# Delta rule in another order: three decay buffers, norms by products with ones, waits by head

**Profiler page.** One profiled execution on the slowest core, in us unless ns is written; L12 is line 12 of the kernel. 1 busy time (PEld: TensorE's weight loads), 2 busy tenths in 40 slices (PEclk: granted clock), 3 DMA queues, 4 the chain that ended last, 5 costly groups with the idle time before them and its releaser, 6 DMA issues. The chain is left out here.

```text
span 1013.9 us, 22945 instructions; the slowest of 8 cores (992.4 to 1013.9 us)
## 1 busy us (share of the span) xinstructions
PE 848.3 (84%) x9259; PEld 618.9 (61%) x9259; DVE 551.5 (54%) x1248; ACT 436.8 (43%) x1194; POOL 385.9 (38%) x343
## 2 busy tenths in 40 slices
PE   6665888977889779897787779568998999997998
PEld 4234766656766567675687655345555666666787
DVE  5856764767847677377762233349874233333311
ACT  2543462544736447353562231128882433333111
POOL 0548470496705867049771110176401000000122
PEclk9797887987979888798877898789998999997999
DMA  4156903058130681304619023135900025000560
GB/s 131 73 136 156 211 12 84 0 168 206 44 78 1 174 209 29 83 1 126 174 45 312 9 68 113 58 86 123 262 31 1 0 73 194 1 1 1 122 209 33
DMA packets 57049, 97.24 MB, mean 96 GB/s; under 512 B 8112, under 2 KB 24272, under 8 KB 56784
## 3 DMA queue, kind: packets, MB, share of 16 engines
q1 hardware_dynamic: 56288, 94.46, 34.7%
q0 software_dynamic: 384, 1.05, 0.3%
q10 hardware_dynamic: 272, 0.26, 0.1%
HBM read 89.58 MB, written 7.62 MB: 96 GB/s over the span
## 5 line engine op out<-in xcount | busy, mean ns | idle before, releaser
L677 POOL TENSOR_TENSOR KQ<-KT,dec 128x512 f32<-128x512 f32 x128 | 180.8, 1445 | 29.5 <-DMA dec<-decay 27.3
L938 PE MATMUL bankP<-XT,W 128*128 128x512 f32 x192 | 101.9, 658 | 17.9 <-DVE VT L1310 7.5
L824 ACT ACTIVATE Qd<-Rc 32x256 f32<-32x256 f32 x160 | 66.1, 413 | 57.6 <-DVE Rc L1453 55.7
L2079 POOL TENSOR_TENSOR e_sg<-e_sg,e_share 128x256 f32<-128x256 f32 x16 | 11.5, 725 | 206.8 <-DMA e_share_rem<-share 177.7
L938 PE MATMUL bankQ<-KQ 128*32 128x32 f32 (+2 forms) x2944 | 55.5, 212 | 38.5 <-issue 24.3
L938 PEld LDWEIGHTS bankQ<-KQ 128*32 128x32 f32 (+1 forms) x2944 | 49.3, 121 | 52.0 <-issue 34.4
L718 POOL TENSOR_TENSOR yrs<-yms,mhalf 128x4 f32<-128x4 f32 x16 | 16.2, 1014 | 155.6 <-DVE yms L1331 155.6
L938 PEld LDWEIGHTS bankP<-XT,W 128*128 128x128 f32 x192 | 36.2, 209 | 58.7 <-issue 32.7
L1380 DVE TENSOR_TENSOR KQ<-QT,dec 128x1024 f32<-128x1024 f32 x28 | 40.4, 1447 | 39.1 <-DMA dec<-decay 37.0
L2716 ACT ACTIVATE c_s<-c_s,c_nmax 128x512 f32<-128x512 f32 x64 | 45.9, 717 | 22.4 <-DVE c_nmax L2794 22.4
L2019 PE MATMUL e_bank_up<-XT_hid,e_gu 128*128 128x256 f32 (+1 forms) x216 | 50.0, 389 | 3.4 <-DVE e_hT L2091 2.4
(11 more groups left out here) (343 smaller groups left out, 2070.5 us busy)
## 6 DMA issues: line engine op xcount, KB each, us to landing
dec<-decay SPq DMA_DIRECT2D x144, 256.0 KB, 5.2
s_all<-in_L_ffn_all SPq DMA_DIRECT2D x9, 768.0 KB, 13.2
e_gu<-in_L_ffn_gate_up SPq DMA_DIRECT2D x9, 736.0 KB, 9.1
l_W<-in_L_ffn_kv_wT SPq DMA_DIRECT2D x8, 512.0 KB, 10.5
e_dn<-in_L_ffn_down SPq DMA_DIRECT2D x9, 384.0 KB, 10.1
decay<-KQ SPq DMA_DIRECT2D x9, 256.0 KB, 2.0
W<-in_L_attn_Wv SPq DMA_DIRECT2D x4, 512.0 KB, 7.7
W<-in_L_attn_Wk SPq DMA_DIRECT2D x4, 512.0 KB, 7.4
```

Source lines behind the costliest of these rows:

```text
L677: last = nc.gpsimd.tensor_tensor(out[:, v], a[:, v], b[:, v], ALU.mult)
L824: last = nc.scalar.activation(Qd[near(j), eight(h), near(j)], Rc[near(j), eight(h), :], ACT.Copy)
L938: return nc.tensor.matmul(out, lhsT, rhs, start=first, stop=last)
```

**Starting point.**

| what | before |
|---|---|
| median of 3 runs | 1,021.78 us |
| the profiled execution: time, span | 1,015.72 us, 1,013.9 us |
| TensorE matmul / weight load busy | 848.3 / 618.9 us |
| VectorE / ScalarE / GpSimd busy | 551.5 / 436.8 / 385.9 us |
| spans of the eight cores | 992.4 to 1,013.9 us |
| granted clock of the eight cores | 0.890 to 0.917 |
| span from 62 to 578 us | the four groups of the delta rule |

**Reference program.**

```python
q = short_conv(x @ Wq, conv_q); k = short_conv(x @ Wk, conv_k); v = short_conv(x @ Wv, conv_v)   # conv of 4 taps, silu
q = l2norm(q) * SCALE
k = l2norm(k)
g = -exp(A_log) * softplus(x @ Wf1 @ Wf2 + dt_bias)     # one decay for 16 features
beta = sigmoid(x @ Wb)
def step(S, inp):
    qt, kt, vt, gt, bt = inp
    S = S * exp(gt)[..., None]
    err = einsum('bhk,bhkv->bhv', kt, S)
    S = S + kt[..., None] * (bt[..., None] * (vt - err))[:, :, None, :]
    return S, einsum('bhk,bhkv->bhv', qt, S)
o = scan(step, S0, (q, k, v, g, beta))
y = o * silu(x @ Wg + bg)
y = y * rsqrt(mean(y * y) + EPS) * norm_w
return y @ Wo
```

**Change tried.**

- `dec` has three buffers in rotation; the suffix decays are no longer loaded by group but turned once into `sufT`. The keys for `ktm` are transposed unscaled at the start of a group and multiplied by `sufT` on VectorE as they leave PSUM (before: scaled on GpSimd, transposed late, copied on ScalarE).
- The norms: ScalarE squares whole heads into SBUF and TensorE multiplies them with a column of ones (before: transposes, then squares with a row sum). GpSimd keeps the root; the small products go to VectorE. Those of the keys are taken in the group before.
- GpSimd signals each head of the scaled keys, and the pair products wait by head. Level 0 scales the odd tokens only. Level 1 of the next group is scaled by chunk, inside the chunk loop.
- The values times `brk` and the diagonal of `Aqk` go from VectorE to ScalarE, the clearing of `R` from GpSimd to ScalarE (three parts of it only). `Qd` shares its memory with `R`.
- Projections: before, 4 in the elimination, 7 in the chunk loop, 1 in the next group; after, 4, 3 in the joins, 5 in the chunk loop, 0.

```diff
+    NL = LEVELS + 1
+    DECS = 3
+    GATES = (1, 0, 2, 3)
+    JOINED = 7
+    AFTER_Y = (None, 8, 10, 11)
+    AFTER_S = (7, 9, None, None)
...
-        Qd = sb("Qd", [P, CELLS, P])
+        Qd = R
...
 # SyncE
+            def load_decay(grp, k):
+                j = dec_of(grp, k)
+                if k >= DECS:
+                    sp.wait_ge(head_scaled, SLOTS * (LEVELS * grp + k - DECS + 1))
+                    sp.wait_ge(q_scaled, LEVELS * grp + k - DECS + 1)
...
 # GpSimd
+                if k == 0:
+                    for h in range(SLOTS):
+                        v = slice(h * T, (h + 1) * T)
+                        pool.wait_ge(silu_done, PRE * grp + SLOTS + h + 1)
+                        last = nc.gpsimd.tensor_tensor(up(KQ[0][:, 0, v], 1), up(KT[:, v], 1), up(d[:, v], 1),
+                                                       ALU.mult).then_inc(head_scaled, 1)
+                elif k < LEVELS:
+                    if k > 1:
                         pool.wait_ge(*QU.full(("pairs", grp, k - 2)))
-                    by_head(KQ[k % 2][:, 0, :], KT[:, :], d).then_inc(scaled, 1)
+                    for h in range(SLOTS):
+                        v = slice(h * T, (h + 1) * T)
+                        nc.gpsimd.tensor_tensor(KQ[k % 2][:, 0, v], KT[:, v], d[:, v], ALU.mult
+                                                ).then_inc(head_scaled, 1)
...
-                then(nc.gpsimd.tensor_scalar(ss[:, v], sq[:, v], 1e-6, None, ALU.add))
-                then(nc.gpsimd.tensor_tensor(rr[:, v], ss[:, v], mhalf[:, :], ALU.pow))
...
+                nc.gpsimd.tensor_tensor(rr[:, v], ss[:, v], mhalf[:, :], ALU.pow).then_inc(stat_rooted, 1)
...
             def body(grp, more):
-                norms(0, grp)
-                if grp == 0:
-                    scale(1, grp)
-                for k in range(2, LEVELS):
+                for k in range(2, LEVELS + 1):
                     scale(k, grp)
-                if grp:
-                    pool.wait_ge(*TU.full(("u", grp - 1, TPB - 1)))
-                    nc.gpsimd.memset(R[:, :, :], 0.0).then_inc(R_cleared, 1)
-                scale(LEVELS + 1, grp)
-                scale(LEVELS, grp)
                 norms(1, grp)
                 pool.wait_ge(norm_ready, 2 * (grp + 1))
-                for c in range(TPB):
-                    scale_y(c, grp)
-                    if more and c >= TPB - 2:
-                        pool.wait_ge(silu_done, PRE * (grp + 1) + 2 * SLOTS)
-                        scale(c - (TPB - 2), grp + 1)
+                scale_y(0, grp)
+                if more:
+                    scale(0, grp + 1)
+                    scale_next(0, grp + 1)
+                    scale_next(1, grp + 1)
+                scale_y(1, grp)
+                if more:
+                    scale_next(2, grp + 1)
+                scale_y(2, grp)
+                if more:
+                    norms(0, grp + 1)
+                    scale_next(3, grp + 1)
+                scale_y(3, grp)
...
 # TensorE
+            def norm(grp, m):
+                which, b = divmod(m, SLOTS)
+                units, x = sum_units(which), ("norm", grp, which)
+                pe.wait_ge(squared, 2 * SLOTS * grp + m + 1)
+                for i in range(4):
+                    t = 4 * b + i
+                    last = mm(units.tile(x)[:, t:t + 1], squares_of[m % 2][:, i * P:(i + 1) * P], ones[:, 0:1])
...
                     s = 1 << l
+                    pe.wait_ge(head_scaled, SLOTS * (LEVELS * grp + l) + b + 1)
                     if b == 0:
-                        pe.wait_ge(scaled, NL * grp + l + 1)
                         pe.wait_ge(q_scaled, LEVELS * grp + l + 1)
...
+                gates(1, 0)
+                gates(1, 1)
                 if grp:
-                    project(PRE - 1, grp)
+                    y_out(grp - 1, TPB - 2)
+                turn_keys(0)
+                gates(0, 0)
+                gates(0, 1)
+                level(0)
+                turn_keys(1)
...
+                norm(grp, 4)
+                norm(grp, 5)
+                level(1)
+                turn_keys(2)
...
+                level(2)
+                gates(3, 0)
+                gates(3, 1)
+                level(3)
+                for b in range(SLOTS):
+                    turn_values(b)
+                level(4)
                 if more:
                     pe.wait_ge(v_loaded, 16 * (grp + 2))
+                    project(0, grp + 1)
                 for l in range(SMALL):
                     eliminate(l, 0)
                     eliminate(l, 1)
-                    if more and l < SLOTS:
-                        project(l, grp + 1)
+                    if more and l < SLOTS - 1:
+                        project(l + 1, grp + 1)
...
                 join_a()
-                turn_keys(0)
-                turn_keys(1)
+                project(4, grp + 1)
                 join_b()
-                turn_keys(2)
-                turn_keys(3)
+                project(5, grp + 1)
...
 # ScalarE
+            def squares(grp, m):
...
+                nc.scalar.activation(squares_of[m % 2], (KT, QT)[which][:, b * T:(b + 1) * T], ACT.Square
+                                     ).then_inc(squared, 1)
...
+                def take_values(b):
+                    x = ("vt", grp, b)
+                    act.wait_ge(*PU.full(x))
+                    act.wait_ge(norm_ready, 2 * grp + 1)
+                    for i in range(4):
+                        t = 4 * b + i
+                        last = nc.scalar.activation(bv[:, t, :], PU.tile(x)[:, i * P:(i + 1) * P], ACT.Copy,
+                                                    scale=brk[:, t:t + 1])
+                    last.then_inc(bv_ready, 1)
...
 # VectorE
+                def take_keys(b):
...
+                    of = sufT[:, :, head * NG:(head + 1) * NG].unsqueeze(2).broadcast_to([P, TPB, P // NG, NG])
+                    nc.vector.tensor_tensor(ktm[:, 4 * b:4 * b + 4, :].rearrange("p c (a n) -> p c a n", n=NG),
+                                            PU.tile(x)[:, :].rearrange("p (c a n) -> p c a n", c=TPB, n=NG), of,
+                                            ALU.mult).then_inc(ktm_ready, 1)
```

More of the change, by code:

```diff
@@ L414, in delta_block @@
         wo_loaded = sem("wo_loaded")
-        dec_loaded = [sem(f"dec_loaded{j}") for j in range(2)]
+        dec_loaded = [sem(f"dec_loaded{j}") for j in range(DECS)]
         tap_done = sem("tap_done")
@@ L457, in p_units @@
                 if g:
-                    order += [proj(g, PRE - 1), out(g - 1, TPB - 2), out(g - 1, TPB - 1)]
+                    order += [out(g - 1, TPB - 2)]
+                order += [(("kt", g, b), (ktm_ready, SLOTS * g + b + 1)) for b in range(SLOTS - 1)]
+                if g:
+                    order += [out(g - 1, TPB - 1)]
+                order += [(("kt", g, SLOTS - 1), (ktm_ready, SLOTS * (g + 1)))]
                 order += [(("vt", g, b), (bv_ready, SLOTS * g + b + 1)) for b in range(SLOTS)]
                 if more:
-                    order += [proj(g + 1, b) for b in range(SLOTS)]
-                order += [(("kt", g, b), (ktm_ready, SLOTS * g + b + 1)) for b in range(SLOTS)]
-                for c in range(TPB):
[L464 to L470, removed]
+                    order += [proj(g + 1, n) for n in range(JOINED)]
+                    for c in range(TPB):
+                        order += [proj(g + 1, n) for n in (AFTER_Y[c], AFTER_S[c]) if n is not None]
+                        if c >= 2:
+                            order += [out(g, c - 2)]
+                else:
                     order += [out(g, c) for c in range(TPB - 2)]
@@ L474, in q_units, with key_sums @@
         def q_units():
-            order = []
+            def key_sums(g):
+                return ("norm", g, 0), (stat_taken, 2 * g + 1)
+            order = [key_sums(0)]
             for g in range(GROUPS):
@@ L489, in y_units @@
             for g in range(GROUPS):
-                order += [(("gate", g, b), (gate_added, TPB * g + b + 1)) for b in range(1, TPB, 2)]
+                order += [(("gate", g, b), (gate_added, gates_done(g, b))) for b in range(1, TPB, 2)]
                 order += [product(g, l, 0, 0) for l in range(SMALL)]
@@ L497, in d_units @@
         def d_units():
-            order = []
+            order = [(("suf",), (suf_turned, 1))]
             for g in range(GROUPS):
-                order += [(("gate", g, b), (gate_added, TPB * g + b + 1)) for b in range(0, TPB, 2)]
+                order += [(("gate", g, b), (gate_added, gates_done(g, b))) for b in range(0, TPB, 2)]
                 order += [product(g, l, 0, 1) for l in range(SMALL)]
@@ L508, in t_units @@
             for g in range(GROUPS):
-                order += [(("norm", g, m), (squared, 2 * SLOTS * g + m + 1)) for m in range(0, 2 * SLOTS, 2)]
+                order += [(("norm", g, 1), (stat_taken, 2 * (g + 1)))]
                 order += [product(g, l, 1, 0) for l in range(SMALL)]
```

(68 more changed lines are left out.)

412 lines of the change are left out of this document (211 added, 201 removed).

**Outcome.** Run time went up by 4.5%.

The change makes the kernel slower: 1.045 of the kernel before (95% interval 1.037 to 1.053); medians of ten runs each are 1,079.81 and 1,024.51 us. Ratios and intervals leave executions out in which one die ran slower; medians don't. The profiled execution took 1,063.17 us.

What follows compares the result with a forecast made beforehand. GpSimd's key scalings were taken to pace the levels, where TensorE idles. Gains of 6 + 1.3 + 3 = 10 us a group gave 40 us over four groups, 38 kept: from about 1,018 to 980 us, range 958 to 1,009.

Steps and rivals of the forecast that it cites:

- GpSimd's scalings of the keys pace the levels: In the pair levels, 214 to 247 us, GpSimd, busy 28.8 of 33 us, sets the pace at 1.4 us a head.
- 10 us a group: In the delta rule, the summed gain for four heads: 6 us from level 2, 1.3 and 3 us from transfer waits.
- Level 2 starts 6 us earlier.: In the levels, key norms leave GpSimd's path ahead of level 2's scaling, so level 2 starts some 6 us earlier.
- The waits for transfers go, 1.3 and 3 us a group.: In the levels, a third decay buffer removes waits of 1.30 and 2.91 us, and 2.98 us on VectorE.
- The last chunks give back only the projection moved out of them.: In the last chunks, TensorE, busy 26.4 of 28 us, sets the time; only the projection moved out is saved.
- It would not be faster if ScalarE, carrying the values, held TensorE up.: In the delta rule, ScalarE's added work delays TensorE 12 us a group, ending about 1,026 us; within 2% had chance 0.18.
- Waits by head: In the levels, TensorE starts a level a little sooner by waiting for each head's scaled keys: under 1 us.
- norms by products save TensorE nothing: In the norms, products load 128x128 weights for one column each, so TensorE's saving is nothing.

**Why the prediction was wrong.**

**What was forecast and what came.** Forecast was a gain of 38 us, from about 1,018 to 980 us, with the range 958 to 1,009. The kernel became slower, 1.045 (1.037 to 1.053), some 46 us. The main cause lies in two places of the order in which engines do their work. In the levels, TensorE waits for ScalarE to take the values between level 3 and level 4, 15.8 us in the profile; with the values on VectorE and half of them a level earlier, that alone brought 1.045 down to 1.010. In the last chunk, a projection waits for a PSUM bank that VectorE empties too late, 12.3 us in the profile; with the convolution that empties it done one chunk earlier, that alone brought it down to 1.017. With both the kernel took 1.002 (0.996 to 1.008) of the time before. So the loss is accounted for; that the forecast gain didn't come either is the step that follows.

**"GpSimd's scalings of the keys pace the levels": the step that failed.** The forecast read it from busy times: in one group of the kernel before GpSimd was busy 27.5 of the 29 us of this stage and TensorE 18.2, which read as room. It then counted a gain for each microsecond taken from GpSimd. But TensorE waited for GpSimd's keys only 14.2 us in the whole delta rule, 12.5 of them in the first group and under 1 us in each later one. So by the trace there weren't 10 us a group to win there. In the group of the forecast's rows it was 0.73 us, ahead of level 4. After the change these waits are gone, and TensorE itself holds the stage: the change puts y products and key turns between the levels, norms by products where transposes stood, and all four heads of the values ahead of level 4, where there had been two. Gates and values stood there before too. The scaling of a level waits for the products of two levels before, so whatever stands ahead of a level in TensorE's order holds GpSimd as well: its scalings waited 48.5 us for TensorE's products. The levels went from 126 to 155 us over the four groups. By the Trainium skill, "TensorE: Matmul & The Clock Gate", section "Step-by-step: what each phase is for", weight loads may be pulled ahead, but matmuls stay in program order. The trace agrees: level 4's keys lay ready from 247.8 us while TensorE stood 3.14 us for the values in front of it.

**"Level 2 starts 6 us earlier."** GpSimd began to scale level 2 3.1 us after level 0's first product instead of 4.9, so 1.8 us of the 6 were won. The level's products came 18.7 us after level 0's, before 15.1: the use was later.

**"The waits for transfers go, 1.3 and 3 us a group."** They went: the scalings of the queries waited 39.1 us before, 37.0 of them for decays, and 0.0 after. But the 3 us, a wait of 2.98 us on VectorE and 2.91 on GpSimd, were read as right ahead of the elimination. They are those of level 6, at 240.9 us, and the elimination's first product had begun at 238.20; the stage of the levels, read as 214 to 247 us, was 209 to 238. The wait lay ahead of VectorE's first subtraction of the elimination instead. What its end is worth there no run took apart; the elimination as a whole took 116 instead of 123 us.

**"The last chunks give back only the projection moved out of them."** Mis-sized, and the cost on the other side was left out. The chunk loop lost two projections, seven to five, and three stand in the joins. There two of them took 3.78 us each, at the lower of the two clocks, where one in the chunks takes 1.88; the joins went from 63 to 82 us. The chunks gave back 2 us in place of some 11 (two projections of 1.88 us in three groups), because in each of these groups the last chunk now has the bank wait of 3.71 us and behind it a projection at the lower clock, 1.9 us longer. The forecast had no term for either: the joins were not looked at, and the lists that hand the PSUM banks on were not followed through VectorE's order. With only the convolution moved, so that the bank is free in time, the chunks fell from 187 to 169 us. With the projections merely put back into the chunk loop the joins fell to 67 us and the chunks rose to 210: no gain, with the bank wait still there. Both together were not tried.

**"It would not be faster if ScalarE, carrying the values, held TensorE up."** This way was named and priced at 12 us a group, which ended at 1,026 us, within 2% of before; that class was given 18 in 100, and slower by over 2% was given 8. It is nearly half of what happened: with the values on VectorE the levels fell by 5 us a group (155 to 135 us over four). ScalarE had them behind the last gate's silu and eight spreads of 3.39 us in all. So the mechanism was seen; what was missing was that the 40 us of gain beside it would not be there.

**Waits by head.** TensorE waiting for each head of the scaled keys and not for a whole level was forecast to win under 1 us a level. With waits by level the levels took 158 instead of 155 us and the delta rule ended 2 us earlier, which is no difference.

**What stays open.** With both places mended the levels take 133 us and not the 86 that 10 us less in each group would have meant. The query norms hold part of them: put later, alone, they took 155 to 147 us. The forecast had it that norms by products save TensorE nothing; they cost it 18 us more of busy time, 41.8 beside 24.0 for the transposes of before. The keys turned early are between the levels too; no run tried the levels without them. Whether the values cost their time by the engine or by their place was not separated. The joins stay 16 us longer than before in that run; without projections in them, in a run that had the bank wait, they took 67 us. That the first group starts 6 us later no run took apart.

**What to carry to other kernels.**

A busy time near the length of a stage doesn't yet say that the engine paces it: look up how long the engine behind it really waited for it, group by group. And an engine with idle time may have no room, if its program is in order and the idle lies between links of a chain: before moving work onto it, list what then stands ahead of each link, and what that work waits for in turn. Follow every buffer that is handed on by a list through the other engine's order as well: the work that frees the bank must not stand behind something that needs a product issued after the bank's next use. And price a product moved to another stage at the clock that the stage has in the profile.

**What the runs showed of the hardware.**

- The granted clock can be low in a stage in which the profile shows TensorE nearly always busy: in the joins of the kernel after it was busy 20.22 of 23.70 us, by number mostly with products of 32x32 and 64x64 blocks, and the clock was 0.68. A projection (two products of 128x512) took 3.78 us there and 1.88 us in the chunks, a ratio of 2.0, which are the two levels of 1.2 and 2.4 GHz. "TensorE: Matmul & The Clock Gate" in the Trainium skill, section "What's actually happening", has these two states; the trace agrees.
- Streams of hundreds of small products break off for some 2 to 5 us with nothing to wait for that the profile shows: 4.44 us inside level 4, in the middle of which, from 255 to 259 us, the DMA engines were 0.87 busy. The kernel before has such gaps as well (4.27 us in level 1 of the same group), and more of them: ahead of products into `bankQ`, the bank of the levels, waits of this kind sum to 24.3 us there and to 18.2 us after, so they don't make it slower. What causes them no run here shows.
- A product of a 128x128 block with one column of ones took as long as its weight loads: four of them take 0.95 us at full clock (their weight loads 0.97) and 1.87 us at half (1.78), beside 0.60 us for four transposes of such blocks. In sum the products with ones keep TensorE busy for 41.8 us, where the transposes that the norms needed before took 24.0.
